# Fourier mixer on eight cores: the first image's y kept as plain fp32, its second transform as one fp32 product, x loaded first

**Profiler page.** The page is one execution under the profiler, slowest core; times in us unless marked ns, Lnnn a source line. Parts: engine busy times, 40 slices in busy tenths (PEclk is TensorE's granted clock), DMA queues, the critical chain, the costliest instruction groups (busy, mean ns, idle before and its releaser), DMA issues.

```text
span 745.8 us, 14214 instructions; the slowest of 8 cores (737.5 to 745.8 us)
## 1 busy us (share of the span) xinstructions
PE 688.3 (92%) x5624; PEld 625.0 (84%) x5624; DVE 487.8 (65%) x1129; ACT 443.2 (59%) x785; POOL 152.0 (20%) x134
## 2 busy tenths in 40 slices
PE   1798999998999899998999899998999899998984
PEld 0598888988999788887999788887999788887973
DVE  0486655574687666676787766676787666666755
ACT  2786666764344578875454578875454566665320
POOL 2002444320000244440000244440000154440000
PEclk9977888888899899999999999999999899999997
DMA  7972000001556750000666850000566300000567
GB/s 218 280 232 81 1 1 1 2 1 41 162 178 201 225 198 2 1 1 2 180 202 196 237 204 2 1 2 1 167 200 202 111 2 1 1 2 1 171 211 226
DMA packets 33576, 77.31 MB, mean 104 GB/s; under 512 B 4099, under 2 KB 4741, under 8 KB 33510
## 3 DMA queue, kind: packets, MB, share of 16 engines
q1 hardware_dynamic: 33506, 76.40, 33.9%
q10 hardware_dynamic: 4, 0.00, 0.0%
HBM read 51.22 MB, written 25.17 MB: 102 GB/s over the span
## 4 chain that ended last, share of the span: by engine, by line
PE 82%; DMA 8%; DVE 5%; ACT 3%; SPq 1%; issue 1%; DVEq 0%; ACTq 0%
PE banks L472 26%; PE banks L500 15%; PE banks L403 10%; PE banks L526 10%; DMA out<-ring 4%; PE banks L540 4%; PE banks L442 4%; PE banks L541 4%; PE banks L444 4%; PE banks L443 4%; DMA tile<-x 3%; DVE y L821 2%; DMA ring<-x 1%; DVE ring L925 1%; ACT y L599 1%
## 5 line engine op out<-in xcount | busy, mean ns | idle before, releaser
L380 POOL TENSOR_TENSOR rest<-room,high 96x512 fp32r<-96x512 f32 (+1 forms) x64 | 78.4, 1242 | 433.0 <-ACT high L666 321.2
L500 PE MATMUL banks<-w_t_high,room 128*128 128x192 f16 x520 | 116.7, 254 | 2.4 <-DVE z L911 2.4
L599 ACT ACTIVATE y<-banks 128x512 f16<-128x512 f32 (+2 forms) x112 | 65.0, 620 | 85.1 <-PE banks L403 84.5
L472 PE MATMUL banks<-high,w_high 97*128 97x512 f32 (+5 forms) x272 | 113.5, 418 | 0.0
L526 PE MATMUL banks<-gh,z 128*128 128x128 f32 x768 | 103.8, 281 | 5.9 <-DVE z L911 5.9
L472 PE MATMUL banks<-high,w_rest 97*128 97x512 f32 (+5 forms) x272 | 107.1, 395 | 0.0
L442 PE MATMUL banks<-fh_high,y 128*128 128x128 f16 (+1 forms) x512 | 99.9, 233 | 7.7 <-DVE y L821 7.7
L403 PEld LDWEIGHTS banks<-fx_scaled,tile 128*128 128x128 f32 x712 | 96.8, 203 | 12.1 <-DVE y L821 4.6
L403 PE MATMUL banks<-fx_scaled,tile 128*128 128x128 f32 x712 | 98.7, 289 | 7.2 <-DVE y L821 7.2
L526 PEld LDWEIGHTS banks<-gh,z 128*128 128x128 f32 x768 | 98.0, 197 | 8.0 <-issue 6.7
L899 DVE SCALAR_TENSOR_TENSOR room<-banks,room 128x512 f16<-128x512 f32 (+2 forms) x68 | 45.3, 666 | 86.6 <-ACT room L685 86.3
(11 more groups left out here) (126 smaller groups left out, 1323.5 us busy)
## 6 DMA issues: line engine op xcount, KB each, us to landing
tile<-x SPq DMA_DIRECT2D x32, 768.0 KB, 13.9
ring<-x SPq DMA_DIRECT2D x96, 256.0 KB, 3.9
out<-ring SPq DMA_DIRECT2D x96, 256.0 KB, 2.8
z<-w SPq DMA_DIRECT2D x1, 194.0 KB
z<-w SPq DMA_DIRECT2D x1, 192.0 KB
gw<-g_w SPq DMA_DIRECT2D x1, 128.0 KB, 17.7
mir<-mirror SPq DMA_DIRECT2D x1, 128.0 KB, 15.7
fx<-f_x SPq DMA_DIRECT2D x1, 64.0 KB, 10.9
```

Source lines behind the costliest of these rows:

```text
L380: nc.gpsimd.tensor_tensor(rest[k % 2][0:C, part, 0:m * P], xs[k % 2][:, part, 0:m, :].rearrange("c k m -> c (k m)"), high[k % 2][0:C, part ...
L472: last = nc.tensor.matmul(o[:, 0:m * P], w, v, start=q == 0, stop=q == len(terms) - 1)
L500: last = nc.tensor.matmul(o[:, i], v[:, modes], w[:].rearrange("p (r c) -> p r c", r=2), start=q == 0, stop=q == len(terms) - 1)
```

**Old kernel.**

| what | value |
|---|---|
| time, median of 3 runs | 745.38 us (745.37 to 766.44) |
| the profiled execution | 747.64 us, span of its slowest core 745.8 us (cores 737.5 to 745.8) |
| TensorE busy | 688.3 us, 92% |
| VectorE, ScalarE, GpSimd busy | 65%, 59%, 20% |
| chain that ended last | TensorE 82%, DMA 8%, VectorE 5%, ScalarE 3% |
| granted clock of TensorE, mean of the core | 0.934 |
| granted clock, 23.6 to 33.2 us | 1.00 |
| granted clock, 36.8 to 40 us | 0.50 |
| granted clock, 40 to 55, 95 to 175 and 190 to 200 us | 0.81 to 0.82 |
| granted clock, 210 to 230, 270 to 360, 450 to 540 and 630 to 680 us | 1.00 |

**Computes.**

```python
xs = jnp.fft.rfft2(x, axes=(1, 2))             # x: (4, 128, 128, 768) fp32
xs = xs.reshape(4, 128, 65, 8, 96)             # 8 blocks of 96 channels
xr, xi = jnp.real(xs), jnp.imag(xs)
o1r = relu(xr @ w1[0] - xi @ w1[1] + b1[0])    # per block; w1, w2: (2, 8, 96, 96)
o1i = relu(xi @ w1[0] + xr @ w1[1] + b1[1])
o2r = o1r @ w2[0] - o1i @ w2[1] + b2[0]
o2i = o1i @ w2[0] + o1r @ w2[1] + b2[1]
out_c = softshrink(o2r, 0.01) + 1j * softshrink(o2i, 0.01)
out = jnp.fft.irfft2(out_c, s=(128, 128), axes=(1, 2)) + x
```

**Modification.** For image 0 alone, y is no longer scaled and no longer split: `copy_y` moves a piece from PSUM to SBUF as fp32, on ScalarE for 21 pieces and on VectorE for 7. Its stage B is one fp32 product for each slot, against a table `fh_scaled` which carries the scale, in place of three fp16 products. Stage A of image 0 uses the unscaled table throughout, so it waits for a piece of x and a free PSUM bank and not for the scale; it has four banks in place of seven. ScalarE takes sums and copies load by load. The sums of the weights come after six pieces of A, the sums over the channels after 20. On the queue, the table f_x and two loads of x go ahead of the weights, and the other tables and the ring wait until the last load of x has landed. Images 1 to 3 are as they were.

```diff
--- before.py
+++ after.py
@@ -28,7 +28,7 @@
 O_ROW = 64
 
 
-def fourier_mixer_kernel(nc, x, w1, w2, b2, f_x, f_h_high, f_h_rest, f_h_low, g_h, g_w, mirror, out):
+def fourier_mixer_kernel(nc, x, w1, w2, b2, f_x, f_h, f_h_high, f_h_rest, f_h_low, g_h, g_w, mirror, out):
     F32, F32R, F16 = mybir.dt.float32, mybir.dt.float32r, mybir.dt.float16
     I32 = mybir.dt.int32
     ALU = mybir.AluOpType
@@ -46,7 +46,8 @@
 
     PIECES = [(sum(sizes[:i]), m) for sizes in [[GC] * (GROUPS - 3) + [3, 1, 2, 2, 2, 1, 1]] for i, m in enumerate(sizes)]
     NP = len(PIECES)
-    FIRST_BANKS = 7
+    FIRST_VECTOR = [g for g in range(6, NP) if g % 3 == 2]
+    WEIGHT_PIECES, SUM_PIECES = 6, 20
     E_BANKS, F_BANKS, A_BANKS, U_TILES = 2, 3, 3, 4
     F_BEHIND, A_BEHIND = 2, 3
     CK = 4
@@ -133,6 +134,8 @@
         w2_t2_bias = sb("w2_t2_bias", [P, 2 * C], F16)
         fx = sb("fx", [P, P])
         fx_scaled = sb("fx_scaled", [P, P])
+        fh = sb("fh", [P, P])
+        fh_scaled = sb("fh_scaled", [P, P])
         fh_high = sb("fh_high", [P, P], F16)
         fh_rest = sb("fh_rest", [P, P], F16)
         fh_low = sb("fh_low", [P, P], F16)
@@ -186,6 +189,7 @@
         w2_sums, b2_sums = d_bank[0][:, 0:2 * C], d_bank[1][:, 0:2 * C]
 
         fx_in = sem("fx_in")
+        fh_in = sem("fh_in")
         tables_in = sem("tables_in")
         w_in = sem("w_in")
         x_loaded = [sem(f"x_loaded{q}") for q in range(LOADS)]
@@ -195,7 +199,8 @@
         signed = sem("signed")
         w1_scaled = sem("w1_scaled")
         fx_ready = sem("fx_ready")
-        y_scaled = sem("y_scaled")
+        first_y = sem("first_y")
+        first_y_vector = sem("first_y_vector")
         y_high = sem("y_high")
         magnitudes = sem("magnitudes")
         w_summed = sem("w_summed")
@@ -255,9 +260,11 @@
 
             return [g for g in range(NP) if PIECES[g][0] // GC == group]
 
-        def first_pieces(n, g):
-
-            return n == 0 and g < FIRST_BANKS
+        def first_ready(g):
+
+            if g in FIRST_VECTOR:
+                return first_y_vector, FIRST_VECTOR.index(g) + 1
+            return first_y, g + 1 - sum(v < g for v in FIRST_VECTOR)
 
         def o_banks(k):
 
@@ -266,7 +273,7 @@
         def a_banks(n):
 
 
-            return c_bank + b_bank[3:4] if n else c_bank + b_bank + d_bank[1:2]
+            return c_bank + b_bank[3:4] if n else b_bank
 
         def a_bank(n, g):
             return a_banks(n)[g % len(a_banks(n))]
@@ -286,6 +293,11 @@
 
         y_columns = y[:].bitcast(F16).rearrange("p k c -> p (k c)")
 
+        def first_slots(g):
+
+            c0, m = PIECES[g]
+            return y[:, :, c0:c0 + m]
+
         def a_piece(n, g):
 
             m = PIECES[g][1]
@@ -312,12 +324,12 @@
 
         @block.sync
         def _(sp):
-            def load_x(n):
+            def load_x(n, first=0, end=LOADS):
                 if n:
 
                     sp.wait_ge(summed, sums_before(n))
                     sp.wait_ge(summed_vector, 1)
-                for q in range(LOADS):
+                for q in range(first, end):
                     if n:
 
                         sp.wait_ge(a_done, (n - 1) * NP + sum(c0 < (q + 1) * CL for c0, _ in PIECES))
@@ -338,10 +350,13 @@
                 sp.wait_ge(added, i + 1)
                 sp.dma_start(out[n, :, g * GC:(g + 1) * GC, :], ring[:, i % RING]).then_inc(ring_stored[i % RING], 16)
 
+            sp.dma_start(fx[:], f_x).then_inc(fx_in, 16)
+            load_x(0, 0, 2)
             sp.dma_start(w1_raw, w1).then_inc(w_in, 16)
             sp.dma_start(w2_raw, w2).then_inc(w_in, 16)
-            sp.dma_start(fx[:], f_x).then_inc(fx_in, 16)
-            load_x(0)
+            load_x(0, 2, LOADS)
+            sp.dma_start(fh[:], f_h).then_inc(fh_in, 16)
+            sp.wait_ge(x_loaded[LOADS - 1], 16)
             for dst, src in ((gw[:], g_w), (fh_high[:], f_h_high), (fh_rest[:], f_h_rest),
                              (fh_low[:], f_h_low), (gh[:], g_h), (mir[:], mirror)):
                 sp.dma_start(dst, src).then_inc(tables_in, 16)
@@ -394,11 +409,14 @@
                 c0, m = PIECES[g]
                 if g >= len(a_banks(n)):
 
-                    pe.wait_ge(y_ready, n * NP + g - len(a_banks(n)) + 1)
+                    if n:
+                        pe.wait_ge(y_ready, (n - 1) * NP + g - len(a_banks(n)) + 1)
+                    else:
+                        pe.wait_ge(*first_ready(g - len(a_banks(n))))
                 if c0 % CL == 0:
 
                     pe.wait_ge(x_loaded[c0 // CL], 16 * (n + 1))
-                table = fx if first_pieces(n, g) else fx_scaled
+                table = fx_scaled if n else fx
                 for c in range(m):
                     last = nc.tensor.matmul(a_bank(n, g)[:, c * P:(c + 1) * P],
                                             tile[:, c0 + c, :], table[:], start=True, stop=True)
@@ -427,7 +445,11 @@
             def stage_b(n, k):
                 if k == 0:
 
-                    pe.wait_ge(y_ready, (n + 1) * NP)
+                    if n:
+                        pe.wait_ge(y_ready, n * NP)
+                    else:
+                        pe.wait_ge(first_y, NP - len(FIRST_VECTOR))
+                        pe.wait_ge(first_y_vector, len(FIRST_VECTOR))
                 if k >= 2:
 
                     pe.wait_ge(combined, n * NCH + k - 1)
@@ -438,6 +460,10 @@
 
                         rows = P if slot % HALF < HALF - 1 else C
                         hi, lo = (y_columns[:, (2 * slot + part) * C:(2 * slot + part) * C + rows] for part in range(2))
+                        if n == 0:
+                            last = nc.tensor.matmul(o[0:C, i * P:(i + 1) * P], y[:, slot, :], fh_scaled[:], start=True,
+                                                    stop=True)
+                            continue
                         o = o[0:rows, i * P:(i + 1) * P]
                         nc.tensor.matmul(o, hi, fh_high[:], start=True, stop=False)
                         nc.tensor.matmul(o, hi, fh_rest[:], start=False, stop=False)
@@ -541,22 +567,17 @@
                 nc.tensor.matmul(odd_part(g), gw_scaled[:, 1, :], u[:, :, NCOS:P], start=True,
                                  stop=True).then_inc(f_done, 1)
 
-            weight_sums()
-
             pe.wait_ge(fx_in, 16)
-            pe.wait_ge(w_bounds, 1)
-            for g in range(FIRST_BANKS):
+            for g in range(NP):
+                if g == WEIGHT_PIECES:
+                    weight_sums()
+                if g == SUM_PIECES:
+                    channel_sums(0)
                 stage_a(0, g)
-            channel_sums(0)
             for n in range(IMAGES):
                 if n == 0:
 
                     pe.wait_ge(fx_ready, 1)
-                if n == 0:
-                    for g in range(FIRST_BANKS, NP):
-                        stage_a(n, g)
-                if n == 0:
-
                     pe.wait_ge(w1_ready, 1)
                     pe.wait_ge(w2_ready, 1)
                     pe.wait_ge(tables_in, 16 * TABLES)
@@ -593,16 +614,12 @@
             def split_y(n, g):
 
                 act.wait_ge(a_done, n * NP + g + 1)
-                if first_pieces(n, g):
-
-                    act.wait_ge(y_scaled, g + 1)
                 nc.scalar.activation(y_slots(g, 0), a_piece(n, g), ACT.Copy, scale=1 / SPLIT).then_inc(y_high, 1)
 
-            def scale_y(g):
+            def copy_y(g):
 
                 act.wait_ge(a_done, g + 1)
-                act.wait_ge(scale_ready, 1)
-                nc.scalar.activation(a_piece(0, g), a_piece(0, g), ACT.Copy, scale=y_scale[0]).then_inc(y_scaled, 1)
+                nc.scalar.activation(first_slots(g), a_piece(0, g), ACT.Copy).then_inc(first_y, 1)
 
             def weight_magnitudes():
 
@@ -708,21 +725,17 @@
 
             for dst, src in ((b2_rows[O_ROW:O_ROW + 1, :], b2), (b2_rows[96:97, :], b2)):
                 act.dma_start(dst, src).then_inc(w_in, 16)
-            weight_magnitudes()
-            for q in range(SUMS - 1):
-                sum_x(0, q)
+            for q in range(LOADS):
+                if q == 1:
+                    weight_magnitudes()
+                for i in (2 * q, 2 * q + 1):
+                    if i < SUMS - 1:
+                        sum_x(0, i)
+                for g in range(NP):
+                    if PIECES[g][0] // CL == q and g not in FIRST_VECTOR:
+                        copy_y(g)
+            bias_rows(0)
             for n in range(IMAGES):
-                if n == 0:
-                    for g in range(FIRST_BANKS):
-                        scale_y(g)
-                        if g:
-                            split_y(n, g - 1)
-                    split_y(n, FIRST_BANKS - 1)
-                if n == 0:
-                    for g in range(FIRST_BANKS, NP):
-                        split_y(n, g)
-                        if g == NP // 2:
-                            bias_rows(n)
                 for k in range(-3, NCH):
                     if 0 <= k + 2 < NCH:
```

(29 more changed lines are left out.)

**Forecast.** Up to 58.6 us image 0's start (x, ScalarE's sums, the scale, then A) was taken as the bound, then TensorE, busy almost without a break. 745.4 - 15.5 (earlier B) + 8.5 (fp32 products) = 738.4 us, between 732 and 744.

**Effect.** The kernel now needs 3.2% less time.

The changed kernel took 721.2 us at its lowest (721.23; median of four runs 731.42, highest 741.63), the kernel before 745.38 us: a ratio of 0.968, 95% interval 0.9652 to 0.9708, and so 24 us faster. The median is no guide here: in one of the four runs cores 4 and 5, and in another cores 0 to 3, had a mean clock of about 0.94 and spans of 734.7 to 739.8 us, where all other cores had 0.97 to 0.99, and the ratio leaves those two runs out.

The account below looks back on a forecast made before the run.

Parts of the forecast that it names:

- the one on the clock: TensorE's granted clock, called the uncertain part: 0.81 from 40 us to beyond 200 us, 1.00 after; a same-moment end shrinks the gain to about 5.5 us.
- if it is shorter: Case of a shorter low-clock stretch at 0.81: the gain grows; no size given.
- The gain before B: Image 0's start: A no longer waits for the scale, ScalarE sets the pace, B starts 15.5 us earlier, about 43 us.
- The price of the fp32 products: B of image 0: 0.07 us more for each of about 127 slots, 8.5 to 9 us, all on TensorE.
- The mechanism: From B on TensorE is busy almost without a break, so B's earlier start and TensorE's added work both reach the end.

**Why the prediction was wrong.**

The prediction was 738.4 us, 7 us faster than 745.4, with a range of 732 to 744 us. Measured were 721.2 us and a ratio of 0.968, 24 us faster.

**The main cause of the measured outcome is TensorE's clock in the kernel before, and not the work that the change moved.** In the first comparison the kernel before ran at a granted clock of 0.81 from 45 to 209 us, and the changed kernel, in its profile, at 1.00. Beside each other in a later comparison, where the kernel before has a mean clock of 0.976 or more on every core, the same two kernels take 720.9 and 721.2 us, a ratio of 0.9996 (0.9982 to 1.001). The kernel before took 721.5, 720.9 and 721.9 us in later comparisons on three chips (medians of 7, 23 and 11 runs) against 745.4 us in the first comparison; the changed kernel took 721.2 us both times, at its lowest in the first comparison and in the median of the later one. So the 24 us are the price of the stretch at 0.81 in the kernel before.

**The step that failed** is the one on the clock. The prediction read the 0.81 of 40 to beyond 200 us as a property of that part of the program which the changed kernel would share, allowed for a gain of more than 7 us only "if it is shorter", and put no number on the case that it is not there. The trace of the kernel before could price that case. From the first product of B to that of E it took 115.3 us for image 0 at 0.81, and 102.0 us for image 1 (247.6 to 349.6 us), at 1.00 for most of the way:

```profile
L442 PE MATMUL banks<-fh_high,y x137: 219/219/314, 247.6 to 419.7; 128*128 128x128 f16 x135, 128*96 128x128 f16 x2
L526 PE MATMUL banks<-gh,z x192: 273/275/348, 349.6 to 407.0; 128*128 128x128 f32 x192
```

In later runs the same fp16 work of image 0 took 100.5 to 101.2 us, which makes the stretch worth 14 to 15 us up to E. Another 9.6 us lie between E's first product and the end, 6.1 of them ahead of B of image 1, where E ran at 0.81 for its first 35 us. What the other 3.5 us are is not shown. The Trainium skill, "TensorE: Matmul & The Clock Gate", Part 1, describes a peak-current limiter that takes a whole die to "K/N = 13/16 (2.4 GHz × 13/16 = **1.95 GHz**)". The trace agrees with the level, 0.81, and with the die: cores 0 to 3 fell together near 45 us, cores 4 to 7 near 47 us. The same section has the lower clock held while the load lasts. Here the measurement differs: it ended at 209 us with TensorE busy for 2.00 of 2.00 us on either side, and in 39 of 41 later executions of the same program on three chips no core's mean clock was below 0.976, which leaves no room for it.

**The gain before B** was forecast as 15.5 us and was mis-sized. In the first comparison B came 7.6 us earlier (58.6 to 51.0 us on core 1). Without the stretch on either side it is 4 to 8 us: B started at 55.2 and 56.1 us with A as before, and at 48.2 to 51.0 us with the new A. Its worth to the end, measured with the fp16 products kept, is a ratio of 0.9936, 4.4 us. What was missed are ScalarE's waits: the sum had ScalarE start near 10 us and then work without a break. With two loads of x ahead of them the weights landed at 19.3 us instead of 12.7, TensorE stood still for 5 us and then worked at 0.50 until about 30 us, and ScalarE waited 6.0 us for the weights and 10.2 us for pieces of A (core 1). With the weights put ahead of all of x they landed at 14.2 us and x at 16.0 instead of 8.3 us; ScalarE's waits came to 19.6 us where they had been 19.1, and the time stayed at 720.3 us.

**The price of the fp32 products** was forecast as 8.5 to 9 us and was 3.6 to 3.8 us, measured twice in the kernel before, with the order of A kept and y written as fp32 (ratios 1.005 and 1.0049). The difference of a slot was read at 0.81, 0.07 us. At 1.00 it is 0.044 us, which makes 5.6 us for 127 slots; from B to E the fp32 products cost 4.1 us (104.6 against 100.5 us), and where the rest of the 5.6 us went is not shown.

**The mechanism was right as far as it went**: an earlier B and dearer products both go to the end, the first with 4.4 us for a B that came 5.2 us earlier (55.2 against 50.0 us), the second with 3.6 us for 4.1 us up to E. By themselves they come to 4.4 us gained and 3.6 us lost, and so to nothing: 0.9936 x 1.005 = 0.9986, and 0.9996 measured.

**What stays open** is why the kernel before had the stretch in the first comparison and the changed kernel, in its profile, did not. It is not even clear that the change kept it away: in one of the changed kernel's four executions there cores 0 to 3, and in another cores 4 and 5, had a mean clock of 0.936 to 0.942 and spans of 734.7 to 739.8 us, close to the 0.933 to 0.947 and 737.5 to 745.8 us of the kernel before. Where in those executions the low clock lay no profile shows. The traces exclude B as its beginning, since the clock fell more than 10 us before B began. A theory was that the dense A at the head brings it. A variant of the changed kernel with all sums first, whose A is as dense (TensorE busy 16.00 of 16.00 us), showed no stretch; but beside it the kernel before took 721.5 us and had none either, so the theory is not refuted for the conditions of the first comparison. The number of that comparison's chip is not recorded and no later run brought the stretch back, so the chip, the moment and the kernel are not told apart.

**What to carry to other kernels.**

Ahead of any sum, compare the granted clock of like stages within one program: here images 1 to 3 ran B, C and D at 1.00, but for a few us at their start, and image 0 at 0.81. That alone does not say what brings the low clock; the same program, run again later on three chips, was 24 us shorter without any edit. Such a stretch is a case of its own in a forecast, with a time and a chance. And when a change measures at several times its sum, run the unedited kernel before again, at another time and on other chips, before looking for a mechanism in the code.

When loads are put in another order at the head of a program, something else is put back: write down when each consumer's last input lands, not only when the first one does.

**What the runs showed of the hardware.**

- A stretch at a granted clock of 0.81 began on the four cores of a die within one window of 2 us (44 to 46 us on cores 0 to 3, 46 to 48 us on cores 4 to 7), a few us after all of them had come back from 0.50 to 1.00, and ended near 209 us on all eight, under a TensorE as busy as before. The same program had a mean clock of 0.976 to 0.990 on all cores in 39 of 41 executions on chips 1, 8 and 13, which leaves no room for such a stretch, and was 24 us shorter there; whether the first comparison ran on one of these chips is not recorded.
- At 1.00 an fp32 product of 128 columns takes 0.218 us (16 instructions, eight products, 1.75 us), and three fp16 products about 0.17 us (1.33 us for the eight slots between D and C: 97.93 - 94.93 - 1.67); at 0.81 it was 0.267 and 0.195 us.
- With GpSimd copying x at the same time (eight copies of 2.8 us or more), VectorE's chain for the weights ended at 41.1 us instead of 34.2 us: its scaling of z took 2.9 us instead of 0.5, its cast of the high part 2.9 instead of 0.4, and a small copy 2.8 instead of 0.2. With the rest part filled by VectorE ahead of that chain, B started at 50.0 us.
- Two inputs on one queue trade their waits: with the weights behind two loads of x, ScalarE waited 5.5 us for x and 4.8 us for the weights; with the weights first, 13.9 us for x and not for the weights. B's first product was at 48.2 and 48.5 us.
